# One stage for the context preparation, the first normalisation and the weights of attention 0

### What does this kernel compute?

```python
def reference(x, ctx_768, mask_BxS2_bf1, ...):
    x = x + _L0_xattn_ref(_layernorm(x, axis=-1), ctx_768, L0_xattn_Wq, L0_xattn_bq, L0_xattn_Wkv, L0_xattn_bkv,
                          L0_xattn_Wo, L0_xattn_bo)
    x = x + _L0_ffn_ref(_layernorm(x, axis=-1), ...)
    ...                                   # three more layers: attention, then feed-forward
    return x

def _layernorm(x, axis=-1, eps=1e-05):
    m = jnp.mean(x, axis=axis, keepdims=True)
    v = jnp.var(x, axis=axis, keepdims=True)
    return (x - m) / jnp.sqrt(v + eps)
```

### What does the change do?

The stage that loads `x`, `context_prep`, the first `renorm` and the weight stage of attention 0 become one stage, `prologue`. `nat` and `tr` have four buffers each in place of two. The banks of turned context are copied out by ScalarE, which also issues the stores as before, through a ring of five PSUM banks. The loads of context 0, then `x`, then contexts 1 to 3 are issued without waiting. VectorE normalises `x` meanwhile (it also squares, which ScalarE did), builds the spreading matrices and copies out the weights. TensorE turns and spreads the weights after contexts 8 and 9, and turns `x` after contexts 10 to 13. `Wkv` comes in one transfer and its bias in one; six transfers bring all weights. They were 68: 64 of keys and values, row block by row block, and four others. Keys and values are now parted in the copy out of PSUM, and `Wq` is spread by a broadcast in one copy, not by four matmuls.

```diff
+DEEP = 4
-def context_prep(nc, g, ctx_d, mask_d, ctx_t):
+def prologue(nc, g, a, ctx_t, wk, wv, wq3, bq3, wo6, ob):
-        nat = st.sb("nat", [NK, 2, KT, C])
-        tr = st.sb("tr", [C, 2, S])
+        nat, tr = st.sb("nat", [NK, DEEP, KT, C]), st.sb("tr", [C, DEEP, S])
-        ps = [st.ps(f"ps{n}", [P, 512]) for n in range(6)]
+        banks = [st.ps(f"bank{n}", [P, 512]) for n in range(5)]
+        side = [st.ps(f"side{n}", [P, 4, P]) for n in range(3)]
...
+            load(0)
+            sp.dma_start(g.x[:], a["x"].rearrange("b l d -> (b l) d").rearrange("(t p) d -> p t d", p=P)).then_inc(x_in, 16)
+            for n in range(1, DEEP):
+                load(n)
+            sp.dma_start(mask8[:], a["mask_BxS2_bf1"]).then_inc(mask_in, 16)
+            for n in range(DEEP, B):
+                sp.wait_ge(turned, BANKS * (n - DEEP + 1))
+                load(n)
+                if n == DEEP:
+                    sp.dma_start(wkv[:, :, 0:C], a["L0_xattn_Wkv"].rearrange("(m p) c -> p m c", p=P)
+                                 ).then_inc(weights_in, 16)
+                    sp.dma_start(wq[:], a["L0_xattn_Wq"]).then_inc(weights_in, 16)
+                    sp.dma_start(wo_raw[:], a["L0_xattn_Wo"]).then_inc(weights_in, 16)
...
+                if n == DEEP + 4:
+                    sp.wait_ge(mask_done, 2)
+                    sp.dma_start(ctx_t[:, C + 1, :], maskf[:]).then_inc(mask_out, 16)
...
+            def turn_context(n):
+                pe.wait_ge(loaded[n % DEEP], 32 * (n // DEEP + 1))
+                for k in range(BANKS):
+                    v = BANKS * n + k
+                    if v >= 5:
+                        pe.wait_ge(kept, v - 4)
+                    for q in range(GT):
+                        m = pe.transpose(banks[v % 5][0:C, q * NK:(q + 1) * NK], nat[:, n % DEEP, k * GT + q, :],
+                                         g.ident[0:NK, 0:NK])
+                    m.then_inc(turned, 1)
...
+            for n in range(B):
+                turn_context(n)
+                if n == 8:
+                    turn_weights_0()
+                if n == 9:
+                    pick_weights()
+                if 10 <= n < 14:
+                    turn_x(*groups[n - 10])
...
         @block.scalar
         def _(act):
-            for i in range(0, NP):
-                for h in range(2):
-                    act.wait_ge(kept, 6 * i + 3 * h + 3)
-                    act.dma_start(ctx_t[bass.ds(2 * i + h, 1), 0:C, :].rearrange("o r s -> (o r) s"), tr[:, h, :]
-                                  ).then_inc(stored[h], 16)
+            for n in range(B):
+                for k in range(BANKS):
+                    v = BANKS * n + k
+                    act.wait_ge(turned, v + 1)
+                    if k == 0 and n >= DEEP:
+                        act.wait_ge(stored[n % DEEP], 16 * (n // DEEP))
+                    act.activation(tr[:, n % DEEP, k * BK:(k + 1) * BK], banks[v % 5][0:C, 0:BK], ACT.Copy
+                                   ).then_inc(kept, 1)
+                act.wait_ge(kept, BANKS * (n + 1))
+                act.dma_start(ctx_t[n, 0:C, :], tr[:, n % DEEP, :]).then_inc(stored[n % DEEP], 16)
...
         constants(nc, g)
-        with ExitStack() as c2:
-            s2 = Stage(nc, c2, "load")
...
-        context_prep(nc, g, a["ctx_768"], a["mask_BxS2_bf1"], ctx_t)
-        renorm(nc, g, "n0", g.x)
...
-            attend("a0", heads=HEADS, kc=1, scale=8.0 ** -0.5,
...
+                prologue(nc, g, a, ctx_t, wk, wv, wq3, bq3, wo6, ob)
+                attend_turned(nc, g, "a0", ctx_t, False, ob, wk, wq3, bq3, wv, wo6)
```

More of the change, by code:

```diff
@@ L135, in _, with bc @@
             band(g.hm64[:], 2, 64, 9)
-def context_prep(nc, g, ctx_d, mask_d, ctx_t):
+def prologue(nc, g, a, ctx_t, wk, wv, wq3, bq3, wo6, ob):
     with ExitStack() as ctx:
-        st = Stage(nc, ctx, "cprep")
-        nat = st.sb("nat", [NK, 2, KT, C])
-        tr = st.sb("tr", [C, 2, S])
+        st = Stage(nc, ctx, "pro")
+        nat, tr = st.sb("nat", [NK, DEEP, KT, C]), st.sb("tr", [C, DEEP, S])
         mask8, maskf = st.sb("mask8", [B, S], U8), st.sb("maskf", [B, S])
-        ps = [st.ps(f"ps{n}", [P, 512]) for n in range(6)]
[L146 to L149, removed]
-        block = ctx.enter_context(nc.Block())
-        ctx_v = ctx_d.rearrange("b (p t) c -> p b (t c)", t=KT)
+        sq = st.sb("sq", [P, NT, D])
+        mu, var, rstd = st.sb("mu", [P, NT]), st.sb("var", [P, NT]), st.sb("rstd", [P, NT])
+        wkv, wq, wo_raw, wo = st.sb("wkv", [P, 2, CO]), st.sb("wq", [P, D]), st.sb("wo_raw", [D, P]), st.sb("wo", [P, D])
+        bq = st.sb("bq", [P, 1])
+        rep3, rep6 = st.sb("rep3", [P, 4, 3, P // 4]), st.sb("rep6", [P, 6, 4, P // 4])
+        banks = [st.ps(f"bank{n}", [P, 512]) for n in range(5)]
+        side = [st.ps(f"side{n}", [P, 4, P]) for n in range(3)]
+        loaded = [st.sem(f"loaded{n}") for n in range(DEEP)]
+        stored = [st.sem(f"stored{n}") for n in range(DEEP)]
+        (x_in, mask_in, mask_done, mask_out, weights_in, turned, kept, dved, centred, varred, powed, normed, rep_made,
+         w_turned, w_kept, picked, pick_kept, x_turned, x_kept) = (st.sem(x) for x in (
+             "x_in", "mask_in", "mask_done", "mask_out", "weights_in", "turned", "kept", "dved", "centred", "varred",
+             "powed", "normed", "rep_made", "w_turned", "w_kept", "picked", "pick_kept", "x_turned", "x_kept"))
+        block = ctx.enter_context(nc.Block())
+        ctx_v = a["ctx_768"].rearrange("b (p t) c -> p b (t c)", t=KT)
+        groups = [(n, 4 * n, min(4 * n + 4, NT)) for n in range(4)]
+        scale = 8.0 ** -0.5
+        def bc(x, a, b):
+            return x[:, a:b].rearrange("p (t o) -> p t o", o=1).broadcast_to([P, b - a, D])
@@ L153, in _, with load @@
         @block.sync
         def _(sp):
-            sp.dma_start(mask8[:], mask_d).then_inc(mask_in, 16)
-            for h in range(2):
+            def load(n):
                 for rows in SPLIT:
[L158 to L170, removed]
+                    sp.dma_start(nat[rows, n % DEEP, :, :].rearrange("p t c -> p (t c)"), ctx_v[rows, n, :]
+                                 ).then_inc(loaded[n % DEEP], 16)
@@ new lines, in _ @@
+            load(0)
[11 more added lines that the diff above has]
+                    sp.dma_start(wo_raw[:], a["L0_xattn_Wo"]).then_inc(weights_in, 16)
+                    with nc.allow_non_contiguous_dma(reason="biases as columns"):
+                        sp.dma_start(wkv[:, :, C], a["L0_xattn_bkv"].rearrange("(m p) -> p m", p=P)
+                                     ).then_inc(weights_in, 16)
+                        sp.dma_start(bq[:], col(a["L0_xattn_bq"])).then_inc(weights_in, 16)
+                        sp.dma_start(ob[:], col(a["L0_xattn_bo"])).then_inc(weights_in, 16)
+                if n == DEEP + 4:
+                    sp.wait_ge(mask_done, 2)
+                    sp.dma_start(ctx_t[:, C + 1, :], maskf[:]).then_inc(mask_out, 16)
@@ L171, in _ @@
             sp.wait_ge(mask_out, 16)
+            sp.wait_ge(weights_in, 96)
         @block.tensor
         def _(pe):
-            def pair(i, first):
-                for h in range(2):
[L177 to L184, removed]
@@ L185, in _ @@
-            pair(0, True)
-            for i in range(1, NP):
-                pair(i, False)
+            def turn_context(n):
[8 more added lines that the diff above has]
+                    m.then_inc(turned, 1)
@@ new lines, in turn_weights_0, with pick_weights @@
+            def turn_weights_0():
+                pe.wait_ge(weights_in, 96)
+                for h in range(2):
+                    pe.transpose(side[0][0:CO, h, :], wkv[:, h, :], g.ident[:])
+                pe.transpose(side[0][:, 2, :], wq[:], g.ident[:])
+                pe.transpose(side[0][:, 3, :], wo_raw[:], g.ident[:]).then_inc(w_turned, 1)
+            def pick_weights():
+                pe.wait_ge(rep_made, 6)
+                for n in range(4):
+                    pe.matmul(side[1][0:96, 3, n:n + 1], rep3[:, n, :, :], bq[:, 0:1], start=True, stop=True)
+                pe.wait_ge(w_kept, 4)
+                for n in range(6):
+                    m = pe.matmul(side[1 + n // 3][:, n % 3, :], rep6[:, n, :, :], wo[:], start=True, stop=True)
+                m.then_inc(picked, 1)
@@ new lines, in turn_x @@
+            def turn_x(n, a, b):
+                pe.wait_ge(normed, n + 1)
+                if n == 1:
+                    pe.wait_ge(pick_kept, 3)
+                if n == 3:
+                    pe.wait_ge(x_kept, 1)
+                for t in range(a, b):
+                    m = pe.transpose(side[n % 3][:, t - a, :], g.xn[:, t, :], g.ident[:])
+                m.then_inc(x_turned, 1)
+            for n in range(B):
[6 more added lines that the diff above has]
+                    turn_x(*groups[n - 10])
@@ L189, in _ @@
         @block.vector
         def _(dve):
+            link = chain(dve, dved)
```

(64 more changed lines are left out.)

### What does the profiler show before the change?

How to read it: one execution, slowest core, us unless ns; L and a number is a source line. 1 busy time by engine, 2 the same in 40 slices (tenths; PEclk the granted TensorE clock), 3 DMA queues, 4 the chain that set the end, 5 groups by cost and what they waited for, 6 DMA issues and landing times. The chain is left out here.

```text
span 4703.3 us, 84805 instructions
## 1 busy us (share of the span) xinstructions
PE 4046.6 (86%) x31351; PEld 3361.9 (71%) x31351; DVE 3344.9 (71%) x6431; ACT 2547.4 (54%) x5650; POOL 2121.7 (45%) x2167
## 2 busy tenths in 40 slices
PE   5399999993699999999999888786999999969684
PEld 4377777773589999999999765554677777757573
DVE  4477777775577777777777788887777777755546
ACT  0056666662256666666666566664566666644341
POOL 0122222221377777777777476665222222214320
PEclk6589999995899999999999898887899999979787
DMA  7345454540101010110011000000545454400471
GB/s 250 106 104 117 107 119 106 122 91 11 31 26 31 26 30 26 31 31 26 26 31 31 19 19 19 19 1 12 120 106 121 107 122 107 110 28 1 109 178 38
DMA packets 102831, 318.55 MB, mean 68 GB/s; under 512 B 36390, under 2 KB 44888, under 8 KB 102424
## 3 DMA queue, kind: packets, MB, share of 16 engines
q1 hardware_dynamic: 98840, 294.71, 26.4%
q10 hardware_dynamic: 3584, 18.43, 1.1%
HBM read 146.07 MB, written 19.54 MB: 35 GB/s over the span
## 5 line engine op out<-in xcount | busy, mean ns | idle before, releaser
L994 POOL TENSOR_TENSOR a1m_prob<-a1m_prob,a1m_den 128x500 f32<-128x500 f32 x672 | 666.2, 1018 | 302.9 <-DVE a1m_den L1148 302.9
L1174 ACT ACTIVATE a1m_prob<-a1m_ps_s,a1m_neg_max 128x500 f32<-128x500 f32 x672 | 446.9, 674 | 486.1 <-DVE a1m_neg_max L1127 486.1
L1124 DVE TENSOR_REDUCE a1m_bank_max<-a1m_ps_s 128x1 f32<-128x500 f32 x672 | 451.7, 678 | 231.9 <-PE a1m_ps_s L1042 231.3
L711 DVE TENSOR_REDUCE a0m_bank_max<-a0m_ps_s 112x1 f32<-112x500 f32 x768 | 484.4, 669 | 134.8 <-PE a0m_ps_s L579 134.3
L711 DVE TENSOR_REDUCE a2m_bank_max<-a2m_ps_s 112x1 f32<-112x500 f32 x768 | 484.2, 669 | 131.6 <-PE a2m_ps_s L579 131.0
L1075 PE MATMUL a1m_ps_o<-a1m_prob_t,a1m_cn 125*96 125x256 f32 (+1 forms) x3456 | 502.7, 299 | 0.4 <-DVE a1m_prob_t L1136 0.4
L1075 PEld LDWEIGHTS a1m_ps_o<-a1m_prob_t,a1m_cn 125*96 125x96 f32 x3456 | 467.6, 161 | 33.2 <-issue 0.6
L1042 PE MATMUL a1m_ps_s<-a1m_cxt,a1m_qhi 96*128 96x500 f32 x1344 | 435.7, 405 | 3.9 <-POOL a1m_cxt L972 2.1
L794 ACT ACTIVATE a0m_prob_t<-a0m_ring 125x448 f32<-125x448 f32 x768 | 385.5, 547 | 77.0 <-PE a0m_ring L533 74.5
L794 ACT ACTIVATE a2m_prob_t<-a2m_ring 125x448 f32<-125x448 f32 x768 | 385.2, 547 | 74.5 <-PE a2m_ring L533 72.0
L1136 DVE TENSOR_TENSOR a1m_prob_t<-a1m_ps_t,a1m_prob_t 125x512 fp32r<-125x512 f32 x672 | 420.3, 681 | 1.5 <-ACT a1m_prob_t L1185 1.4
(11 more groups left out here) (769 smaller groups left out, 8961.4 us busy)
## 6 DMA issues: line engine op xcount, KB each, us to landing
a0m_ks<-a0m_k_hi SPq DMA_DIRECT2D x256, 187.5 KB
a2m_ks<-a2m_k_hi SPq DMA_DIRECT2D x256, 187.5 KB
a0m_ks<-a0m_k_lo SPq DMA_DIRECT2D x128, 187.5 KB
a2m_ks<-a2m_k_lo SPq DMA_DIRECT2D x128, 187.5 KB
ctx_t<-cprep_tr ACTq DMA_DIRECT2D x32, 562.5 KB
a0m_raw<-ctx_t SPq DMA_DIRECT2D x32, 562.5 KB
a1m_cxt<-ctx_t SPq DMA_DIRECT2D x32, 562.5 KB
a2m_raw<-ctx_t SPq DMA_DIRECT2D x32, 562.5 KB
```

Of the source, the lines that this page charges most:

```text
L711: dve.tensor_reduce(bank_max[:, h % 2, u, c:c + 1], ps_s[0:ur, c, 0:BK], AX.X, ALU.max).then_inc(maxed, 1)
L994: pool.tensor_tensor(prob[:, s, at], prob[:, s, at], den[:, s:s + 1].broadcast_to([P, BK]), ALU.mult).then_inc(divided, 1)
L1124: dve.tensor_reduce(bank_max[:, s, k:k + 1], ps_s[:, k, 0:BK], AX.X, ALU.max).then_inc(bank_maxed, 1)
L1174: act.activation(prob[:, s, k * BK:(k + 1) * BK], ps_s[:, k, 0:BK], ACT.Exp, bias=neg_max[:, s:s + 1], accum_out=bank_den[:, s, k:k + 1]). ...
```

### How long did it take before?

| what | value |
| --- | --- |
| time, median of 3 runs | 4708.95 us (4704.9 to 4712.21) |
| the profiled execution: its time, its span | 4705.35 us, 4703.3 us |
| TensorE busy, share of the span | 4046.6 us, 86% |
| VectorE busy | 3344.9 us, 71% |
| ScalarE busy | 2547.4 us, 54% |
| GpSimd busy | 2121.7 us, 45% |
| TensorE's granted clock, mean | 0.913 |
| transfers, mean over the span | 68 GB/s |

### Faster or slower?

The kernel now needs 1.6% less time.

| | before | after | after, run again on another chip |
| --- | --- | --- | --- |
| time, median | 4706.92 us (4702.8 to 4712.21, 4 runs) | 4632.68 us (4620.59 to 4638.12, 4 runs) | 4616.95 us (4615.12 to 4624.79, 5 runs) |
| ratio to the kernel before on the same chip, 95% interval | | 0.9838, 0.9816 to 0.986 | 0.9817, 0.9803 to 0.983 |
| span of the profiled execution | 4703.3 us | 4628.9 us | 4614.5 us |
| attention 0's first load | 201.63 us | 120.21 us | 116.64 us |
| span behind that load | 4501.7 us | 4508.7 us | 4497.9 us |

The kernel is 1.6% to 1.8% faster. The last two rows part the gain: attention 0 starts 81.4 us sooner, 85.0 in the second profile, and what follows, which the change leaves as it was, took 7.0 us more in one profile and 3.8 us less in the other.

A forecast was written before the change was run, and what follows sets the result against it. Context preparation was taken as bound by transfers: about 123 us at share 0.95 make 130 us; from issue at 3.63 us plus 2 us at each end, attention 0 starts near 137 us, 64 to 65 earlier: 4645 us, 4632 to 4660.

The forecast's parts named there:

- the normalisation's stage and the weights' stage vanish, 49.3 us: Before attention 0: stages at 152.33 to 166.11 and 166.11 to 201.63 us, together 49.3 us, go under context transfers.
- the context is bound by transfers and that depth lets them run on: Context preparation: DMA engines 0.85 busy for 137 us; four buffers a side let loads and stores continue without those waits.
- about 123 us at a full share: Context preparation's DMA work: 116.5 and 1.9 us for context, 3.4 us for x, perhaps 1.5 us for weights.
- a share of 0.95 in 130 us: Merged stage before attention 0: DMA engines assumed 0.95 busy, so the transfers take 130 us.
- 32 would take 125 us, which agrees: Cross-check on context preparation: at the old pace of 100 to 147 us, 3.9 us each, 32 contexts take 125 us.
- ScalarE and TensorE allow the pace: Context preparation at 4.0 us a context: TensorE needs 2.7 us, ScalarE 2.6 us plus 0.5 us for the store.
- nothing changes behind attention 0's start: From attention 0's first load, at 201.63 us before, to the end: the change touches nothing there.
- deep loads would crowd out the stores: Context preparation, strongest way to end slower: share falls to 0.58, 123 us of work take 212, time 4723 us; slower 0.01.
- the 4 us of start and barrier: Ends of the merged stage: about 2 us until packets flow, 2 us from the last packet through the barrier.

### Why the prediction had the mechanism right and one term 18 us too long

The main cause: with four buffers a side, loads and stores of the context keep the DMA engines full, and the preparation runs under them. Attention 0, whose first load ends the preparation, starts 81 to 85 us sooner; with the merged stage but two buffers a side it was 51.4 us, and the other 30 came with four. The median time fell by 74 us on one chip (4706.92 to 4632.68 us) and by 89 us on another (4705.6 to 4616.95 us).

**That the normalisation's stage and the weights' stage vanish, 49.3 us: right.** Nothing of them is left on the path; the new stage ends 4.7 us after its last store, as the old one did after 4.5 us. Of the weights' stage, 35.5 us, most was the issuing of 64 small transfers, 0.34 us each: with these merged into four, and nothing else, the stage took 16.1 us and the time came to 4690.67 us, ratio 0.9958 (0.9942 to 0.9974).

**That the context is bound by transfers and that depth lets them run on: right.** Four buffers put alone into the kernel before cut the context's stretch, from its first load to the issue of its last store, from 137.8 to 103.0 us and the time to 4675.32 us, ratio 0.9928 (0.991 to 0.9946). The copies' waits for stores went from 39.5 to 0.3 us. Copies by ScalarE put in alone changed nothing (4708.37 us, ratio 1.0001, 0.9992 to 1.0011). The depth is wanted on both sides: four for loads only, or for stores only, gave stretches of 130.4 and 136.4 us, against 142.0 us for two and two and 111.9 us for four and four.

**That the transfers are "about 123 us at a full share", run at a share of 0.95 in 130 us: this step failed.** With it attention 0's start came to 137 us; it was 120.2 us, and the stretch took 111.85 us in place of 130. The DMA engines' busy share came to 0.99, which with 123 us of work would have made 124 us, some 6 us less than assumed. The other 12 us are the work itself: 0.99 of 111.85 us is 110.7 us for the 37.75 MB (context in and out, `x`, weights, mask) that the 123 us were to cover. A busy share multiplied by time had been taken for a fixed amount of work. It is not: with equal bytes, two buffers a side in the new stage took 0.86 of 142.0 us, 122 us, and four took 111 us in one profile and 107 us in another; eight, at 108 us, are no different from four. Four buffers put alone into the kernel before brought its 117 us to 102. The loads' packets went from 74.0 to 63.8 us while the stores' stayed at 47. What inside a load's packet shrinks when more loads are outstanding is open; no run separates a start-up at each transfer from waiting at the memory.

**That "32 would take 125 us, which agrees", from 3.9 us a context at the old pace: this was no check.** The 3.9 us came from the last 47 us of the double-buffered stage, at a share of 0.91, so they carried the same long packets and part of the same waits. A pace measured under the limit that is to be removed is no second opinion. The pace after is 111.85/32 = 3.5 us, with `x` and the weights in it.

**That ScalarE and TensorE allow the pace: right**, with 53 and 66 us busy of 111.85. TensorE's mean clock in the stretch was 0.84 in place of 0.62.

**That nothing changes behind attention 0's start: right as far as the runs show, but its scatter was left out.** The same program took 4501.7 us there before, 4508.7 and 4497.9 us in two profiles of the changed kernel, and up to 4514.4 us in others; two profiles with attention 0's start within 0.2 us of each other differ by 7.5 us. On the first chip this took back 7 of the 81 us, which brought the median to 4632.68 us, just inside the forecast's 4632 to 4660, by chance; on the other chip it gave 4 us on top, and the median lay 15 us below that range. The range was drawn for the sum and not for this. Where the 7 us went is open: the time that TensorE spent at its lower clock level, which goes with this remainder over eleven profiles, was 666 us both before and after.

**That deep loads would crowd out the stores, as the way to be slower (attention 0 near 216 us, a sum that leaves out the 4 us of start and barrier counted in the forecast): not seen in the changed kernel**, where the stores' packets took 46.8 us against 47.6 with two buffers. With four for the loads and only two for the stores they did grow, to 57.0 us, and the copies waited 69.3 us for them; even that kernel took 4641.62 us.

### What carries over to other kernels?

A DMA share below 1.0 understates what depth can bring: the busy time itself may shrink once more transfers are outstanding, here from 122 us with two buffers a side to 107 to 111 us with four. So price a transfer-bound stage by its bytes at the rate of a saturated stretch (337 to 355 GB/s here), not by share times time. In the kernel before only single slices of 3.4 us came near it (340 to 352 GB/s), so a run with more buffers alone is the surer source. A ring of loads and a ring of stores with a copy between them are held back by the shallower one, so deepen both. Count issues as well as bytes: 64 issues of 0.34 us on one queue were 22 us in which the DMA engines were busy 0.04 of the time.

### What did the hardware show that was not expected?

- The rate at a full share: 355 GB/s, reads and writes together, over 103 us with four buffers in the kernel before, 337 and 347 GB/s in two profiles of the changed kernel, 348 with eight buffers, and 266 at 0.85 busy in the kernel before. The Trainium skill, "HBM Reference", section "Specifications (TRN2)", gives 358 GB/s as one core's share when both cores of a pair stream, and about 425 GB/s for a core that streams alone. The kernel runs on one core, for which the higher figure would hold if the pair's other core was idle, which no run here shows; the traces reached 427 GB/s in a single slice of 2.8 us, but over 100 us they stayed at the lower figure or a little below it.
- TensorE's granted clock scatters between executions of one program, at 0.50 for the first 60 us of attention 0 in one profile and at 0.76 in the second 20 us of them in another. What lies behind attention 0's start took 4497.9 to 4514.4 us for the same code, 0.4%, more than several of the single parts of this change are worth.
- A 128 x 32 copy of VectorE, 181 ns alone, took 5041 ns while GpSimd filled 3 x 6000 elements. VectorE's own fill of that size was unharmed: 5058 ns in attention 0, where 1.9 us of it lie beside GpSimd's fill, and 5058 ns in attention 2, where none do.
